# Graph layer kernel: the edge cell's mix moved from GpSimd to VectorE, the routing gathered into the next chunk's early tiles, the cell steps shifted, the last set placed before the kept sums

### Which function is being tuned?

```python
x = x + gnn(layernorm(x), adj)          # node_adj = edge_adj = adj, diagonal taken out
x = x + experts(layernorm(x))           # 8 experts, top 2 by router logits

# gnn: d = diag(adj)
edge_output = gru(adj_norm @ h, h, edge weights)
edge_support = mean over 3 heads of (softmax(att_i) * adj_norm) @ (h @ W_i)
node_output = gru(edge_support, h, node weights)
return d * edge_output + d * node_output

# gru(x, h): r, z = sigmoid(..), sigmoid(..); n = tanh(inn + r * hn)
#            return (1 - z) * n + z * h
```

### Which lines change?

The edge mix goes from POOL to DVE: the subtraction, then two scalar-tensor-tensor operations in the form that the node mix has. It is a generator, whose three steps stand after tiles 4, 5 and 6. With it ACT's second operation in `edge_gates` goes (the mix takes the raw tanh of the update gate), and the wait `pool_edge`. The routing of sets 0 to 2 starts after tile 3 of the chunk in which the set is placed, with 6 steps a tile; that of set 3 after tile 17 of chunk 6, with 7. Set 3 is placed inside the loop, after tile 25 and before `keep(6)`; the last edge mix stands behind `batch_tables`. Most cell steps stand a tile or more earlier, `edge_reset` a tile later.

```diff
-        SET_STEPS, LAST_STEPS, TAIL_STEPS = 3, 8, 6
+        SET_STEPS, LAST_STEPS, TAIL_STEPS = 6, 7, 6
...
-            def edge_mixed(c):
-                pool.wait_ge(act_cells, acted(c, "etanh"))
...
-                order.done(nc.gpsimd.tensor_tensor(result, h_t[:, c0:c0 + w], cand, ALU.subtract))
-                order.done(nc.gpsimd.tensor_tensor(result, result, update, ALU.mult))
-                nc.gpsimd.tensor_tensor(result, result, cand, ALU.add).then_inc(pool_edge, 1)
...
-                    if c > 0 and third == 0:
-                        edge_mixed(c - 1)
...
-            edge_mixed(NCH - 1)
             to_experts(LAST_SORTED)
...
-                nc.scalar.activation(temporary(c, 2), temporary(c, 2), ACT.Identity, bias=half, scale=0.5)\
...
+                            if 8 <= t < 8 + OF_SET[g][1] - OF_SET[g][0]:
+                                rows_normed(g, t - 8, t - 7)
...
+            def edge_mixed(order, c):
+                dve.wait_ge(act_cells, acted(c, "etanh"))
...
+                yield from order.settled(nc.vector.tensor_tensor(result, h_t[:, c0:c0 + w], cand, ALU.subtract))
+                yield from order.settled(nc.vector.scalar_tensor_tensor(out=result, in0=update, scalar=1.0, in1=result,
+                                                                        op0=ALU.add, op1=ALU.mult))
+                order.step(nc.vector.scalar_tensor_tensor(out=result, in0=result, scalar=0.5, in1=cand, op0=ALU.mult,
+                                                          op1=ALU.add))
...
-                dve.wait_ge(pool_edge, c + 1)
...
-                        if t == 12:
+                        if t == 3:
+                            mixing = edge_mixed(order, k)
+                        if t in (4, 5, 6):
+                            next(mixing, None)
+                        if t == 11:
                             node_candidate(order, k, free[1], free[2])
...
+                            if t == 3:
+                                routing = itertools.chain(deviations(order, g), route(order, g))
+                            if 3 <= t < 10:
+                                for _ in range(SET_STEPS):
+                                    next(routing, None)
...
+                        if t == TILES - 1:
+                            place(order, LAST_SORTED)
...
             keep(last_chunk)
-            place(order, LAST_SORTED)
             batch_tables(order)
+            for _ in edge_mixed(order, last_chunk):
+                pass
```

More of the change, by code:

```diff
@@ L978, in edge_gates @@
                 order.settle()
[L979 to L980 removed]
+                nc.scalar.activation(temporary(c, 1), temporary(c, 1), ACT.Identity, bias=half, scale=0.5)\
                     .then_inc(act_cells, 1)
@@ L1585, in node_mixed @@
                 order.done(nc.vector.tensor_tensor(result, h_t[:, c0:c0 + w], cand, ALU.subtract))
-                order.done(nc.vector.scalar_tensor_tensor(out=result, in0=update, scalar=1.0, in1=result, op0=ALU.add,
-                                                          op1=ALU.mult))
+                yield from order.settled(nc.vector.scalar_tensor_tensor(out=result, in0=update, scalar=1.0, in1=result,
+                                                                        op0=ALU.add, op1=ALU.mult))
                 order.done(nc.vector.scalar_tensor_tensor(out=result, in0=result, scalar=0.5, in1=cand, op0=ALU.mult,
                                                           op1=ALU.add))
-                dve.wait_ge(pool_edge, c + 1)
                 nc.vector.tensor_tensor(temporary(c, 3), temporary(c, 3), result, ALU.add).then_inc(dve_cells, 1)
@@ L1780, in between @@
+                        if t == 13:
+                            mixing = node_mixed(order, k)
+                        if t in (13, 14):
+                            next(mixing, None)
+                        if t == 16:
                             nodes_kept(k, free[0])
-                        if t == 19:
+                        if t == 17:
                             statistics(order, k)
-                    if t == 23:
+                    if t == 21:
                         edge_candidate(order, c)
-                    for g in range(LAST_SET):
-                        if c == KEPT_IN[g] and t == 19:
-                            routing = itertools.chain(deviations(order, g), route(order, g))
-                        if c == KEPT_IN[g] and t > 19 or c == KEPT_IN[g] + 1 and t < 13:
-                            for _ in range(LAST_STEPS if g == LAST_SORTED else SET_STEPS):
+                    for g in range(LAST_SORTED):
+                        if c == KEPT_IN[g] + 1:
+                            if t == 3:
[3 more added lines that the diff above has]
+                                    next(routing, None)
+                            if t == 10:
+                                for _ in routing:
+                                    pass
+                            if t == 13:
+                                place(order, g)
@@ L1790, in between @@
+                    if c == KEPT_IN[LAST_SORTED]:
+                        if t == 17:
+                            routing = itertools.chain(deviations(order, LAST_SORTED), route(order, LAST_SORTED))
+                        if t >= 17:
+                            for _ in range(LAST_STEPS):
                                 next(routing, None)
-                        if c == KEPT_IN[g] + 1 and t == 13 or c == NCH - 1 and t == TILES - 1 and g == LAST_SORTED:
+                        if t == 23:
@@ L1792, in between @@
                             for _ in routing:
                                 pass
-                        if c == KEPT_IN[g] + 1 and t == 14:
-                            place(order, g)
+                        if t == TILES - 1:
+                            place(order, LAST_SORTED)
                 return between
@@ L1818, in _ @@
             keep(last_chunk)
-            place(order, LAST_SORTED)
             batch_tables(order)
+            for _ in edge_mixed(order, last_chunk):
+                pass
             node_candidate(order, last_chunk, bank[5], bank[3])
-            node_mixed(order, last_chunk)
+            for _ in node_mixed(order, last_chunk):
+                pass
             routing = iter(())
```

58 lines of the change are left out of this document (26 added, 32 removed).

### Where does the old version spend its time?

How to read it: one execution, slowest core, us unless ns; L and a number is a source line. 1 busy time by engine, 2 the same in 40 slices (tenths; PEclk the granted TensorE clock), 3 DMA queues, 4 the chain that set the end, 5 groups by cost and what they waited for, 6 DMA issues and landing times.

```text
span 989.4 us, 9230 instructions
## 1 busy us (share of the span) xinstructions
PE 898.6 (91%) x2770; PEld 456.5 (46%) x2770; DVE 663.1 (67%) x1197; ACT 650.0 (66%) x855; POOL 178.7 (18%) x188
## 2 busy tenths in 40 slices
PE   5999999899798998999899899989989996588787
PEld 5634433356575443444344344434434442366642
DVE  6523332452688789779979977997998797242235
ACT  2345555611699879688887968888779773356532
POOL 0000000000002002000205400010570151256540
PEclk9999999999899999999999999999999998799999
DMA  9877766220279994996543232124212200665522
GB/s 287 308 252 276 243 245 242 98 88 17 50 225 209 197 221 113 191 182 109 133 170 107 95 111 100 56 95 171 104 47 103 81 30 0 172 202 170 153 101 119
DMA packets 105101, 145.29 MB, mean 147 GB/s; under 512 B 11708, under 2 KB 51446, under 8 KB 104918
## 3 DMA queue, kind: packets, MB, share of 16 engines
q1 hardware_dynamic: 101782, 137.90, 48.6%
q0 software_dynamic: 3264, 6.74, 1.9%
HBM read 122.02 MB, written 22.60 MB: 146 GB/s over the span
## 4 chain that ended last, share of the span: by engine, by line
PE 70%; DVE 18%; issue 5%; ACT 2%; another core or an unknown queue 2%; SPq 1%; DMA 1%; DVEq 0%; ACTq 0%
PE psum L2219 31%; PE psum L1965 15%; DVE big L1504 9%; PE psum L2049 4%; DVE work L1494 2%; PE psum L2316 2%; PE psum L2077 2%; PE psum L2304 2%; PE psum L2072 2%; PE psum L2073 2%; PE psum L2285 2%; PE psum L2113 1%; PE psum L1948 1%; PE psum L1904 1%
## 5 line engine op out<-in xcount | busy, mean ns | idle before, releaser
L2219 PE MATMUL psum<-big,h 128*128 128x512 f32 (+1 forms) x1092 | 463.9, 578 | 38.4 <-DVE big L1504 38.3
L1504 DVE TENSOR_TENSOR big<-work,big 128x1536 f32<-128x1536 f32 (+1 forms) x182 | 304.5, 1673 | 68.9 <-PE psum L2219 64.6
L2219 PEld LDWEIGHTS psum<-big,h 128*128 128x128 f32 x1092 | 208.3, 195 | 277.3 <-issue 201.7
L961 ACT ACTIVATE work<-work,shift 128x1536 f32<-128x1536 f32 (+1 forms) x182 | 268.4, 1475 | 27.4 <-DVE work L1494 24.9
L945 ACT ACTIVATE work<-rows,h 128x512 f32<-128x512 f32 x234 | 159.2, 712 | 16.2 <-DVE big L1504 14.7
L1965 PE MATMUL psum<-big,h 128*128 128x512 f32 x312 | 146.2, 611 | 0.0
L1494 DVE TENSOR_SCALAR work<-rows,h 128x512 f32<-128x512 f32 x234 | 111.1, 503 | 0.2
L1965 PEld LDWEIGHTS psum<-big,h 128*128 128x128 f32 x312 | 56.6, 192 | 68.6 <-issue 67.9
L755 POOL DMA_INDIRECT sorted_dram<-rows x44 | 68.7, 1562 | 98.4 <-DVE rows L1728 86.2
L719 POOL TENSOR_SCALAR_AFFINE_SELECT big<-big 128x128 f32<-128x128 f32 x50 | 17.2, 344 | 375.8 <-DMA big<-adj_cols_dram 373.5
L821 ACT ACTIVATE work<-big 128x2048 bf16<-128x2048 f32 (+1 forms) x42 | 75.0, 1785 | 12.1 <-POOLq L732 9.5
(11 more groups left out here) (293 smaller groups left out, 888.1 us busy)
## 6 DMA issues: line engine op xcount, KB each, us to landing
big<-adj_cols_dram SPq DMA_DIRECT2D x30, 2048.0 KB, 7.8
sorted_dram<-zeros SPq DMA_DIRECT2D x15, 910.0 KB, 19.2
big<-adj_cols_dram SPq DMA_DIRECT2D x9, 1024.0 KB, 7.4
big<-adj_cols_dram SPq DMA_DIRECT2D x6, 1536.0 KB, 6.7
rows<-stats_dram SPq DMA_DIRECT2D x12, 768.0 KB, 11.7
h_t<-experts_dram SPq DMA_DIRECT2D x17, 257.5 KB
rows<-sorted_dram SPq DMA_DIRECT2D x29, 130.0 KB
h<-experts_dram SPq DMA_DIRECT2D x12, 257.5 KB
```

What stands on the lines that cost most here:

```text
L961: nc.scalar.activation(place, place, ACT.Exp, bias=shift[:, 0:1], scale=-1.0).then_inc(g_e, 1)
L1504: nc.vector.tensor_tensor(wadj[:, n % 2, :, 0:w], wexp[:, n % SLOTS, :, 0:w], ring[:, place:place + 1, 0:w].broadcast_to([128, HEADS, w]), ...
L2219: done = nc.tensor.matmul(sums[i], h[:, t, 0:H], wadj[:, t % 2 if v == "plain" else 0, i, 0:w], start=t == 0, stop=t == TILES - 1)
```

### How fast was the old version?

| | us |
|---|---|
| median of 3 runs | 993.74 |
| the three runs | 992.37, 993.74, 1000.39 |
| the profiled execution's own time | 991.16 |
| its span, first to last instruction | 989.4 |
| PE busy | 898.6 (91%) |
| DVE busy | 663.1 (67%) |
| ACT busy | 650.0 (66%) |
| POOL busy | 178.7 (18%) |

### What was predicted before the run?

PE sets the end, waiting for DVE products that POOL's edge mix delays. Gains of 28.1 us in six stretches, 2 at chunk 0's end and 1.2 after the loop take 991.2 to 959.9 profiled; median 962, range 952 to 980.

### Did it help?

Faster: a run takes 3.4% less time than it did.

The changed kernel takes 961.75 us (median of four runs, 957.56 to 966.78); the kernel before took 994.38 us beside it (four runs). The ratio is 0.966, with a 95% interval of 0.963 to 0.969. The forecast was 962.0, in a range of 952 to 980. The profiled execution took 957.56 us against 991.16, 33.6 us less.

A forecast was written before the change was run, and what follows sets the result against it.

The forecast's parts named there:

- The excess and what makes it: In chunks 1 to 6 PE takes 43.2 us over its need; POOL's edge mix costs DVE 3.1 a chunk.
- The room reckoned by place: At tiles 2 to 9 DVE has 10.4 us of room for 10.9 of work, leaving about half a microsecond's wait.
- The last chunk: Chunk 6, set 3's routing from tile 16 on: 8 us of excess left instead of 12.1, 5.7 of it waits.
- POOL's clearing: Start of chunk 6: the clearing queues behind set 1's 16 indirect DMAs; 2 us counted, between 0 and 6.
- The rival built on this: Indirect DMAs slow down, so chunk 6's first product waits 6 us more than counted: 968 us, chance 0.13.
- Chunk 0's end: The same three edge mix operations, on 256 columns, lie on chunk 1's start: gain 2 us, bounds 0 and 4.
- After the loop: The place of set 3 leaves DVE's path behind the last tile: gain 1.2 us.
- Half the gain: Rival: rooms matching on paper still leave PE waits at tiles 3 to 9, 2.5 us a stretch: 977 us, chance 0.18.
- Slower: Rival: DVE's work adds up behind PE's cell steps at tiles 4 to 6, clock falls: 1003 us, chance 0.04.

The follow-up runs named there:

- e12: Changed kernel with the edge candidate's two operations split behind tiles 21 and 23, in chunk 6 both behind the last product and the place; 956.4 us, ratio 0.961.
- e2: Changed kernel with the edge mix alone put back on POOL, with its semaphore and ACT's second gate operation; 980.0 us, ratio 0.983 to the kernel before.
- e4: Changed kernel with set 1's rows weighed on ACT at tile 24 instead of 15 of chunk 5; 964.6 us, ratio 0.970 to the kernel before.
- e9: The same kernel as e12, the changed kernel with the edge candidate split, in an earlier set of runs; 957.6 us, ratio 0.960 to the kernel before.
- e3: Changed kernel with only the place of set 3 put back behind the kept sums of chunk 6; 963.9 us, ratio 0.967 to the kernel before.
- e7: Changed kernel with only set 3's routing, ranks and place put back to their old positions; 963.2 us, ratio 0.966 to the kernel before.
- e8: Changed kernel with the edge mix back on POOL and the routing of sets 0 to 2 on its old tiles; 991.4 us, ratio 0.994.
- e5: Changed kernel with all routing steps of sets 0 to 2 at once behind tile 3 instead of six a tile; 981.6 us, one run.
- e6: Changed kernel with old cell steps and set 3's old routing and place, node mix cut over tiles 15 and 16; 978.1 us, ratio 0.979.

### Why was the prediction right?

**The excess and what makes it.** Confirmed. PE's need without a wait, 76.8 and 81.3 us by the prediction, is what e12 measures where no wait is left: 76.8 in chunk 1, 81.4 in chunks 2 and 4. The prediction took 3.1 us a chunk for POOL's edge mix from three slowed operations; e2 shows the same 3.1 on three other operations. The stretches forecast for chunks 1 to 5 were 77.5, 82.0, 82.8, 82.0 and 84.8; measured are 77.6, 82.1, 83.2, 82.1 and 83.6. The room reckoned by place held: at tiles 2 to 9 of a routed chunk the waits came to 0.18 and 0.16 us in chunk 3 and 0.46 and 0.19 in chunk 5, against the half microsecond left over. PE's waits for the product came down to 9.4 us, where about 13 were forecast.

**The last chunk.** 80.4 us against 81.6. The waits are 0.33, 0.48, 1.12, 0.66 and 2.29, 4.9 us, where 5.7 were worked out; the fall of the clock, for which I had added 1 us, did not come.

**POOL's clearing.** The one term whose reason failed: "the clearing for chunk 6 stands behind them" is true of the queue, but the 2 us were reckoned to the end of the last DMA's record. In the changed kernel the 16 DMAs even take longer, 681.67 to 716.30, 34.6 us or 2.16 each, and DVE's first product of chunk 6 starts without a wait for POOL at 713.70, 2.6 us before their end. The report's own row shows why nothing comes of it (e4): it comes long before the records end. The trace before had it, at 712.1, so that the clearing had some 28 us to spare at 740 and not 8. The rival built on this was no case at all. The forecast for chunk 5 was 1.2 us too high by this term; without it, it would have been 0.8 too low.

**Chunk 0's end.** 2.9 us against 2, inside its bounds, but made otherwise, so that the nearness is luck. PE's waits for the product there come to 2.50 instead of 3.45 us, 1.0, where the term had half of 3.1; the clock no longer falls, and 18 matmuls that took 9.55 us take 7.96, 1.6, where the term had the rest. The 0.3 left lie ahead of the loop. One profile does not settle it: in e9 and e12, one kernel, chunk 1's attention starts at 316.97 and 315.23.

**After the loop.** 2.0 us against 1.2. Undoing the place alone gives 1.3 back (e3), and 1.7 with set 3's ranks behind the last tile again (e7); the rest was not traced.

**What the prediction left out.** It gave the cell steps no price of their own, only through the rooms by place. Undone alone they are worth 6.4 us. By the parts undone alone the order is: mix on POOL 16.2, cell steps 6.4, routing of three sets 4.8, set 3's routing and place about nothing in the loop. These do not add up to a total by parts, since mix and routing together cost 27.2: where their waits fall together, the clock falls too. So the worth of a part hangs on the others: with the mix on POOL the routing is worth 11.0 us (e8 less e2), and with both undone only 2.5 us are left between e8 and the kernel before for all the rest.

**The rivals.** Half the gain did not happen. Slower needed waits of over 7 us at tiles 3 to 9; e5 shows that this was near in kind, 6.06 us and a halved clock, had the steps been put in one place.

**How near the number came.** For the profiled execution the sum gave 959.9 us, and 957.56 was measured: a gain of 33.6 instead of 31.3. The stretches gave 29.7 for 28.1, chunk 0's end and the way after the loop 0.9 and 0.8 more than their terms, and the experts' part, which had no term, took 1.0 back. That the median came to 0.25 us of the forecast is luck: the profiled execution lies 4.2 us below it, where 2.6 had been added.

### What carries over to other kernels?

A second engine's work that is on no path can still cost the bounding engine through a shared resource; price it in the stretch where it falls, by the operations that grow, before asking whether it is hidden. A buffer two tiles deep hides a fraction of a microsecond a tile, not a sum of them, so side work has to be dealt out by place: in the late tiles, where PE does nothing beside them, one operation of 0.75 us a tile passes and two make PE wait (e12). When an order is written by hand on several engines, moving one step by a single tile can put it behind the step that waits for it (e6: 16 us).

### What did the runs show of the hardware that I had not expected?

A report queued on POOL behind 16 indirect DMAs comes 7.0 us after the first begins, though their records run for 30 us (e4), and 24 us before their end in the changed kernel. The Trainium skill (Perfetto Trace Analysis, sections "GPSIMD Engine Instruction" and "DMA Instruction — SWDGE (GPSIMD)") says that GpSimd is eight processors with queues of their own, of which two make the descriptors. No run here shows which of them does what, nor that the early report comes of it.

The indirect DMAs stay slow in the loop without any tensor operation on POOL beside them, 2.16 us each against 1.27 after the loop, where DVE has no distances to make; that the distances are the cause was not tried.

Of two waits of 2.8 us on PE, in the same kernel and at the same place of two chunks, the clock fell behind one, at a cost of 3.1 us, and not behind the other (e8). Of five waits of 1.9 us at one place it fell behind three (e6).
